# One-hots made further ahead and slot products moved to the building of counts, in a graph network with a routed FFN

**Profile.** How to read it: one execution, slowest core, us unless ns; L and a number is a source line. 1 busy time by engine, 2 the same in 40 slices (tenths; PEclk the granted TensorE clock), 3 DMA queues, 4 the chain that set the end, 5 groups by cost and what they waited for, 6 DMA issues and landing times. The chain is left out here.

```text
span 2677.3 us, 52353 instructions
## 1 busy us (share of the span) xinstructions
PE 2329.0 (87%) x14280; PEld 1945.8 (73%) x14281; DVE 1485.2 (55%) x5131; ACT 1087.5 (41%) x2320; POOL 1277.9 (48%) x1191
## 2 busy tenths in 40 slices
PE   2379999998997899999899779888899999999997
PEld 1356666666665566666666559788899999999997
DVE  7365665656654665566565482655534555554543
ACT  3442333333325333233333236444455444444443
POOL 3636666666660576666666420576201232323322
PEclk9999999999998899999999985999899999999999
DMA  6287777777787676667666670233103333333322
GB/s 142 59 241 225 222 213 224 213 213 223 208 255 246 199 203 192 194 191 199 194 196 196 192 183 0 85 97 90 29 20 84 74 76 75 76 75 59 63 44 36
DMA packets 194170, 388.66 MB, mean 145 GB/s; under 512 B 32654, under 2 KB 116416, under 8 KB 193129
## 3 DMA queue, kind: packets, MB, share of 16 engines
q0 software_dynamic: 100960, 266.28, 37.9%
q1 hardware_dynamic: 66022, 88.45, 11.5%
q10 hardware_dynamic: 27042, 32.60, 3.9%
HBM read 299.71 MB, written 87.41 MB: 145 GB/s over the span
## 5 line engine op out<-in xcount | busy, mean ns | idle before, releaser
L577 POOL DMA_INDIRECT gathered_parts<-table,gnn x900 | 861.3, 957 | 543.2 <-issue 366.5
L1027 PE MATMUL PS<-parts,counts 125*125 125x512 f32 x2500 | 691.1, 404 | 37.0 <-ACT counts L753 37.0
L1027 PEld LDWEIGHTS PS<-parts,counts 125*125 125x125 f32 x2500 | 465.0, 189 | 153.4 <-issue 31.9
L753 ACT CAST counts<-PS 125x500 fp32r<-125x500 f32 (+1 forms) x650 | 350.4, 601 | 361.1 <-PE PS L987 356.5
L1015 PE MATMUL PS<-gathered_parts,slot_hot 128*125 128x512 f32 x900 | 400.0, 449 | 31.1 <-DVE slot_hot L1383 25.2
L655 POOL DMA_INDIRECT out<-H,TOKEN x104 | 186.3, 1791 | 451.7 <-DVE TOKEN L1630 418.8
L1383 DVE TENSOR_SCALAR slot_hot<-gnn 128x125 fp32r<-128x125 f32 x900 | 243.6, 302 | 268.0 <-PE PS L1015 266.2
L1377 DVE TENSOR_SCALAR window_hot<-iota_keys,gnn 128x250 f16<-128x250 f16 x1250 | 367.2, 297 | 7.6 <-issue 6.5
L1378 DVE TENSOR_SCALAR low_hot<-iota_low,gnn 128x128 f16<-128x128 f16 x1250 | 333.0, 267 | 0.0
L1166 PE MATMUL PS<-weight,slot_gelu_parts 128*128 128x256 f32 x2496 | 311.8, 284 | 8.5 <-DVE slot_gelu_parts L1612 8.5
L1166 PEld LDWEIGHTS PS<-weight,slot_gelu_parts 128*128 128x128 f32 x2496 | 302.1, 190 | 10.4 <-DVE slot_gelu_parts L1612 10.4
(11 more groups left out here) (217 smaller groups left out, 2563.1 us busy)
## 6 DMA issues: line engine op xcount, KB each, us to landing
table<-parts SPq DMA_DIRECT2D x50, 448.0 KB
gathered_parts<-table,gnn POOLq DMA_INDIRECT x900
H<-slots SPq DMA_DIRECT2D x51, 265.0 KB, 2.8
slots<-gnn ACTq DMA_DIRECT2D x48, 265.0 KB
z<-gnn SPq DMA_DIRECT2D x100, 125.0 KB, 3.4
loaded<-in_w1p ACTq DMA_DIRECT2D x7, 1024.0 KB, 5.1
loaded<-in_w2p ACTq DMA_DIRECT2D x7, 1024.0 KB, 9.3
z_tiles<-z SPq DMA_DIRECT2D x4, 1500.0 KB, 13.5
```

The costliest lines, as they stand in the source:

```text
L577: nc.gpsimd.indirect_dma_start(out=GATHERED[:, q % RING, k % PER, :].bitcast(F32), out_offset=None, in_=tables[layer], in_offset=bass.Indi ...
L753: nc.scalar.copy(A32[0:NODE, :, 2 * WIN * p:2 * WIN * p + wide * WIN].rearrange("q h (w d) -> q h w d", d=WIN), count_psum[p % 4][0:NODE, ...
L1027: nc.tensor.matmul(sum_psum[0], A32[0:NODE, h, :], H2[0:NODE, h, :], start=h == 0, stop=False)
```

**Timings so far.**

| what | before |
|---|---|
| median of 3 runs | 2678.57 us (2674.29 to 2684.7) |
| profiled execution | 2679.05 us |
| its span | 2677.3 us |
| TensorE matmul busy | 2329.0 us (87%) |
| VectorE busy | 1485.2 us (55%) |
| ScalarE busy | 1087.5 us (41%) |
| GpSimd busy | 1277.9 us (48%) |
| gathers (L577) | 900, 861.3 us busy, 957 ns each |
| dense products (L1027) | 2500, 404 ns each |
| slot products (L1015) | 900, 449 ns each |
| counts copies (L753) | 650, 601 ns each |

**Task.**

```python
def _gin_conv(x, src, dst, n, W1, b1, gamma, beta, W2, b2):
    agg = jax.ops.segment_sum(x[src], dst, num_segments=n)
    h = x + agg
    h = jax.nn.relu(_batchnorm(h @ W1 + b1, gamma, beta))
    return jax.nn.relu(h @ W2 + b2)
...
h = _batchnorm(x, g0, b0)
h = _gin_conv(h, src, dst, n, W1a, b1a, g1, bt1, W1b, b1b)
h = jax.nn.relu(h)
h = _gin_conv(h, src, dst, n, W2a, b2a, g2, bt2, W2b, b2b)
return jax.nn.relu(h)
...
x = x + _L0_gnn_ref(_layernorm(x, axis=-1), edge_index, ...)
x = x + _L0_ffn_ref(_layernorm(x, axis=-1)[None], ...)[0]
```

**Modification.** One-hots of windows are kept for 8 pairs rather than 4 (the new `window_hot` lies over two staging buffers), those of slots for 9 slots rather than 6. VectorE makes 9 slot one-hots and the first 8 pairs of the next tile during the dense products. On TensorE three slot products, not eight, stand between the dense products, at 20, 34 and 48; thirteen stand beside the builds and two behind them. The copy of the turned dense sum goes from ScalarE to VectorE, and the keeping of the dense z moves to the next pair's dense products, so that ScalarE does only counts copies while counts are built. The store of the dense z follows it.

```diff
-HOTS = 6
-EARLY = 8
+HOTS = 9
+EARLY = 3
+AHEAD = 8
...
 # SyncE
                     if not (isinstance(i, int) and i == 0):
+                        store_z(0, i - 1)
                         store_z(1, i - 1)
-                    store_z(0, i)
...
 # ScalarE
                     if not begin:
-                        keep_sum(1, i - 1)
+                        keep_z(0, i - 1)
+                        keep_sum(i - 1)
                         keep_z(1, i - 1)
                     for p in range(PAIRS if more else 0):
-                        if p == 4:
-                            keep_sum(0, i)
-                        if p == 8:
-                            keep_z(0, i)
                         keep_counts(i + 1, p)
...
 # TensorE
                         nc.tensor.matmul(sum_psum[0], A32[0:NODE, h, :], H2[0:NODE, h, :], start=h == 0, stop=False)
-                        if h % 6 == 5:
-                            add_slot(m, par, h // 6)
-                        if h == 10 and not begin:
+                        if h == 12 and not begin:
                             turn_sum(1, i - 1)
-                        if h == 26 and not begin:
+                        if h == 28 and not begin:
                             first_product(1, i - 1)
+                        if h in (20, 34, 48):
+                            add_slot(m, par, (h - 20) // 14)
...
                         if more:
                             build_pair(i + 1, p)
-                        if EARLY + p < SLOTS:
-                            add_slot(m, par, EARLY + p)
+                        add_slot(m, par, EARLY + p)
                         if p == 3:
                             turn_sum(0, i)
-                        if p == 7:
+                        if p == 9:
                             first_product(0, i)
+                    for k in range(EARLY + PAIRS, SLOTS):
+                        add_slot(m, par, k)
...
 # VectorE
-                    if p >= 4:
-                        dve.wait_ge(built, PAIRS * (DENSE * layer + tile) + p - 3)
+                    if p >= AHEAD:
+                        dve.wait_ge(built, PAIRS * (DENSE * layer + tile) + p - AHEAD + 1)
...
-                    for k in range(EARLY):
+                    for k in range(HOTS):
                         hot_slot(i, k)
                     if not begin:
                         count(0, i - 1)
-                    for p in range(PAIRS):
-                        if p == 4:
-                            add_halves(0, i)
-                            if not begin:
-                                count(1, i - 1)
+                    for p in range(AHEAD if more else 0):
+                        windows(i + 1, p)
+                    for k in range(HOTS, HOTS + EARLY):
+                        hot_slot(i, k)
+                    if not begin:
+                        count(1, i - 1)
+                    add_halves(0, i)
+                    for p in range(AHEAD, PAIRS):
                         if more:
                             windows(i + 1, p)
-                        if EARLY + p < SLOTS:
-                            hot_slot(i, EARLY + p)
+                        if p == AHEAD + 2:
+                            keep_sum(i)
+                        hot_slot(i, HOTS + EARLY + p - AHEAD)
+                    for k in range(HOTS + EARLY + PAIRS - AHEAD, SLOTS):
+                        hot_slot(i, k)
```

More of the change, by code:

```diff
@@ L136, in build @@
         FILL = gnn(HB, ROW)
[L137 to L140, removed]
+        LO_AT = room(words=max(2 * KD * CH, AHEAD * 128))
+        RT = [cut(GNN, LO_AT + p * KD * CH, [KD, CH]) for p in range(2)]
+        LO_ = nc.alloc_sbuf_tensor_at("low_hot", [128, AHEAD, 2, 128], F16, offset=E_AT + 4 * LO_AT)
         HOT = gnn_as("slot_hot", (HOTS, NODE + 1), F32R, HOTS * (NODE + 1))
@@ L234, in build @@
         STAGE = sb("STAGE", [128, 2, 2, D])
+        STAGE_AT = nc.sbuf_base - 16 * D
         TMP = sb("TMP", [NODE, 2, 2, D])
+        assert nc.sbuf_base == STAGE_AT + 32 * D and 4 * AHEAD * KEYS <= 32 * D
+        MV_ = nc.alloc_sbuf_tensor_at("window_hot", [128, AHEAD, 2, KEYS], F16, offset=STAGE_AT)
         ROWS = sb("ROWS", [NODE, 3, D])
@@ L431, in store_pair @@
                     if not (isinstance(i, int) and i == 0):
+                        store_z(0, i - 1)
                         store_z(1, i - 1)
-                    store_z(0, i)
                 iterations(sp, store_pair)
+                store_z(0, DENSE - 1)
                 store_z(1, DENSE - 1)
@@ L756, in keep_counts, with keep_sum @@
                         .then_inc(counts_kept, 1)
-                def keep_sum(side, n, layer=layer):
-                    act.wait_ge(sum_turned[side], DENSE * layer + n + 1)
-                    nc.scalar.copy(SUMT[side], sumt_psum[side]).then_inc(sumt_ready[side], 1)
+                def keep_sum(n, layer=layer):
+                    act.wait_ge(sum_turned[1], DENSE * layer + n + 1)
+                    nc.scalar.copy(SUMT[1], sumt_psum[1]).then_inc(sumt_ready[1], 1)
                 def keep_z(side, n, layer=layer):
@@ L777, in keep_pair @@
                     if not begin:
-                        keep_sum(1, i - 1)
+                        keep_z(0, i - 1)
+                        keep_sum(i - 1)
                         keep_z(1, i - 1)
                     for p in range(PAIRS if more else 0):
-                        if p == 4:
-                            keep_sum(0, i)
-                        if p == 8:
-                            keep_z(0, i)
                         keep_counts(i + 1, p)
-                    if not more:
-                        keep_sum(0, i)
-                        keep_z(0, i)
                 keep_index(0, 0)
@@ L793, in _ @@
                 iterations(act, keep_pair)
-                keep_sum(1, DENSE - 1)
+                keep_z(0, DENSE - 1)
+                keep_sum(DENSE - 1)
                 keep_z(1, DENSE - 1)
@@ L986, in build_pair @@
                     for w in range(min(2, WINDOWS - 2 * p)):
-                        t = nc.tensor.matmul(count_psum[p % 4][:, w * KEYS:(w + 1) * KEYS], LO_[:, p % 4, w, :],
-                                             MV_[:, p % 4, w, :], start=True, stop=True)
+                        t = nc.tensor.matmul(count_psum[p % 4][:, w * KEYS:(w + 1) * KEYS], LO_[:, p % AHEAD, w, :],
+                                             MV_[:, p % AHEAD, w, :], start=True, stop=True)
                     t.then_inc(built, 1)
@@ L1372, in windows @@
                         wait_count(dve, built, PAIRS * (DENSE * layer + tile))
-                    if p >= 4:
-                        dve.wait_ge(built, PAIRS * (DENSE * layer + tile) + p - 3)
+                    if p >= AHEAD:
+                        dve.wait_ge(built, PAIRS * (DENSE * layer + tile) + p - AHEAD + 1)
                     for w in range(min(2, WINDOWS - 2 * p)):
                         column = ds(WINDOWS * tile + 2 * p + w, 1)
-                        v.tensor_scalar(MV_[:, p % 4, w, :], IOTAK[:, :], KEYC[:, column], None, ALU.is_equal)
-                        t = v.tensor_scalar(LO_[:, p % 4, w, :], IOTAL[:, :], LOC[:, column], None, ALU.is_equal)
+                        v.tensor_scalar(MV_[:, p % AHEAD, w, :], IOTAK[:, :], KEYC[:, column], None, ALU.is_equal)
+                        t = v.tensor_scalar(LO_[:, p % AHEAD, w, :], IOTAL[:, :], LOC[:, column], None, ALU.is_equal)
                     t.then_inc(windows_hot, 1)
@@ L1395, in count, with keep_sum @@
                             .then_inc(z_counted[side], 1)
+                def keep_sum(n, layer=layer):
+                    dve.wait_ge(sum_turned[0], DENSE * layer + n + 1)
+                    v.tensor_copy(SUMT[0], sumt_psum[0]).then_inc(sumt_ready[0], 1)
                 def hot_pair(m, par, more):
@@ L1457, in _ @@
                     keep_low(CHUNKS - 1, 0)
+                    dve.wait_ge(h1_ready, CHUNKS)
                 else:
```

**Forecast.** GpSimd's gathers were taken to bound a pair: 26.1 us before, never below 22.5 us. With the late ring release about 24.4 us, saving 1.6 us x 50 = 80 us: 2600 us predicted, range 2545 to 2660.

**Effect.** Run time went up by 1.7%.

The changed kernel takes 2723.01 us (median of 4 runs, 2715.51 to 2734.37) where the kernel before takes 2679.53 us: a ratio of 1.0166 with a 95% interval of 1.0120 to 1.0211. It is slower by 1.7%. The profiled execution spans 2715.9 us against 2677.3 us, 38.6 us more.

What follows compares the result with a forecast made beforehand.

Steps and rivals of the forecast that it cites:

- One-hots made ahead no longer limit the building of counts: TensorE's count-building stretch in the aggregation loops: steps of 0.47 us throughout, 8.2 us in all against 9.69 us before.
- the 1.33 us for a slot one-hot: Dense products behind the count-building stretch: TensorE's wait for a slot one-hot before the change, expected to go.
- The 3.5 us that TensorE alone was to gain: Aggregation loops: some 3.5 us a pair to be had if only TensorE counted, before the gathers take most back.
- The late release takes most of the gain back: Ring of 12 slots: last six gathers start at the dense part's end, so TensorE waits about 2 us a pair.
- A pair took 26.1 us before: GpSimd in the aggregation loops: 18 gathers and its waits make 26.1 us a pair, which cannot go below 22.5 us.
- The sum of 22.5 us of gathers and 3.6 us of waits: GpSimd's pair time before: 18 gathers of 0.95 us plus 0.30 us of issue, and 162.7 us of waits spread per pair.
- the 1.6 us that were to be saved in a pair: Aggregation loops: 1.6 us saved in each of 50 pairs, 80 us in the kernel.
- A pair would take 24.4 us after: Aggregation loops after the change: path to slot 15, 0.9 us for what is left, 13.7 us to the next release.
- The rival: Gathers behind the ring: landing takes 4 us or more, a pair 26.5 us, the kernel 2695 us; slower given 0.08.

**Why the prediction was wrong.**

**What set the outcome.** The main cause is the new placement of the slot products: three between the dense products and fifteen in one burst behind them. The gathered rows of a pair's 18 slots (0 to 17) go through a ring that holds 12; its first group, slots 0 to 2, is released only at the end of the dense part, and GpSimd then needs 1.25 us for each gather while TensorE uses a slot every 0.47 us. TensorE's wait for gathered rows went from 5.3 to 156.8 us. With eight slot products put back between the dense ones, and the rest of the change kept, that wait was 14.5 us and the kernel took 2574.33 us where before takes 2673.32 us beside it; the whole change took 2723.01 us against 2679.53 us.

**One-hots made ahead no longer limit the building of counts: right.** The step is 0.47 us throughout, and less its two waits for rows (2.03 and 1.36 us) the stretch looked at took 8.2 us of its 11.6, as forecast. The waits for counts copies and one-hots fell from some 115 us to 13 us. The one-hots ahead and the moved copies together saved 99 us once the placement was put back. One row was misread: the 1.33 us for a slot one-hot are idle time of the weight load, and the product behind it waited 0.90 us:

```profile
1225.99 0.49 PE L1015 MATMUL PS<-gathered_parts,slot_hot 128*125 128x512 f32 x1 [0.90 <-DVE slot_hot L1383]
```

Such waits came to 25.2 us in all 50 pairs, 0.5 us a pair. The 3.5 us that TensorE alone was to gain do not follow from the terms given either (1.5 us of the stretch, 2.2 us of waits and five products of 0.23 us are 4.8 us), but the forecast went by the gathers and does not use them.

**The late release takes most of the gain back: right in kind, too small in size.** This is the step that failed. The prediction reckoned 7.5 us to issue the six gathers that the release of slot 2 lets start, and about 2 us to land: 9.5 us from the use of slot 2 to that of slot 15, and a wait of about 2 us. In one pair of the changed kernel it was 10.9 us (1209.45 to 1220.35) and TensorE waited 3.4 us; its own way to slot 15 was 7.5 us, as forecast. Of the 1.4 us that were missing, 0.8 us passed between the release and GpSimd's next gather, which the sum put at nothing. The rest is landing: from the start of the last gather to its use 3.76 us passed, 2.5 us more than its 1.25 us of issue, where about 2 us had been put. No row of the kernel before shows a landing time, so the 2 us rested on none. The median from issue to landing over the run is 4.0 us, counted from the start of the gather, with GpSimd's own 0.95 us in it. The Trainium skill, in "DMA: Bandwidth & Descriptors", section "Anatomy of one DMA — SWDGE (gpsimd) path", fits 2.0 us plus the bytes over 436,000 per us; for the 262,144 bytes of one gather (128 rows of 512 words) that is 2.6 us, an estimate. The trace has 3.5 to 5.6 us with a median of 4.0, or 3.0 us without GpSimd's own part; the median is more than the page's figure either way, and the measurement decides.

**A pair took 26.1 us before: too much.** It took 25.4 us. The sum of 22.5 us of gathers and 3.6 us of waits counted the 0.30 us ahead of a gather twice wherever that gap was already part of a wait, which 163 waits in some 45 pairs make up to 1.1 us a pair. So 0.7 of the 1.6 us that were to be saved in a pair were never there.

**A pair would take 24.4 us after: it takes 26.0 us.** The forecast's terms (9.5 us to slot 15, 0.9 us for what is left, 13.7 us to the next release) add up to 24.1 us, not 24.4. The 20 of 48 pairs that had the full granted clock took 25.4 us on average, which the 1.4 us of the longer path to slot 15 account for. The other 28 had a granted clock of 0.88 to 0.94 and took 26.45 us. The longest of them, 32.35 us, is the last of the first layer, where TensorE waited three times for rows, 1.93 to 2.71 us each.

**Layer ends: not in the prediction.** The last pair of a layer has no counts to build, and fifteen slot products now stand alone behind its dense part. In the second layer the last slot product starts 12.2 us after the end of the dense part (1548.1 to 1560.3) where it started 5.4 us after it (1518.0 to 1523.4). The two layer ends cost 6.8 and 8.5 us; the first dense part ends 7.6 us earlier.

**The rival came true in its outcome, not in its condition.** The prediction named as its strongest way to the other side that landing takes 4 us or more in place of its 2 us, with 26.5 us a pair and 2695 us. A pair took 26.0 us and the kernel 2723 us, so the slower side, given a chance of 8%, came true. But in the prediction's own count, behind 1.25 us of issue, landing took 2.5 us in the pair looked at, and 2.7 us by the median; the 4.0 us of the profile start earlier. The rest came from the late start of GpSimd, the pair time before the change, which was reckoned too long, the lower clock and the layer ends.

**What stays open.** TensorE's granted clock over two stretches of the loops was 0.96 and 0.95 where it had been 1.00 and 0.99. With the placement put back it was 0.99 and 1.00. Pairs that had the full clock tell the waits from the clock: 25.15 us on average before (44 of 48), 25.40 us with the change (20), 23.13 us with the placement put back (47). So at full clock the new placement costs 2.3 us a pair, and that alone uses up the gain of the one-hots; the fall of the clock came on top. It comes with the longer waits, but its own share is not split off, since pairs with a lower clock also waited otherwise. Why it falls in one pair and not in the next is not shown: the pair with waits of 2.03 and 1.36 us kept 1.00.

**What to carry to other kernels.**

A producer that keeps up on average can still stall a consumer that takes its items in a burst: count from the release of the slot that lets the producer start to the use of the item, with the measured landing time, and compare that with the time in which the consumer gets there. Moving work that prepares operands ahead and moving the work that consumes them are two changes; time them apart: here the first, with the moved copies, gained 99 us, and the second, added to it, lost 149 us. When idle times of one engine are added to busy and issue times to get a period, check the sum against the distance between two like instructions of the timeline.

**What the runs showed of the hardware.**

An indirect gather of 128 rows of 2 KB landed 3.5 to 5.6 us after its start on GpSimd, in the median 4.0 us, in the changed kernel; with the slot products spread, the median was 3.7 us although more was moved per us (244 against 215 GB/s from 300 to 800 us). In the pair shown the DMA engines were 46 to 81% busy from 1211 to 1221 us. Both speak against full DMA engines as the reason for the landing time; the reason is not shown. GpSimd issued the next gather 1.25 us after the last, without waiting for it to land. After the end of the product that released a group, GpSimd's next gather began 0.8 us later, in the changed kernel, with the ring in groups of two, and with the slot products set earlier alike.

The granted clock over the loops was 0.96 and 0.95 with the waits for rows and 0.99 and 1.00 without them. In the changed kernel, after a wait of 2.08 us that ended at 682.00 us, it dropped to 0.50 from 684 to 690 us, its lower level, 1.2 of 2.4 GHz. In the kernel before it dropped to 0.50 from 560 to 562 us, after waits of 0.68 and 1.54 us. That waits of this length go with a lower clock had not been expected. They do not always: a pair with waits of 2.03 and 1.36 us kept 1.00.
